# FFN work at later places in its slots, and the product with the inverse norms split over GpSimd and VectorE

**Profiler page.** The page is one execution under the profiler, slowest core; times in us unless marked ns, Lnnn a source line. Parts: engine busy times, 40 slices in busy tenths (PEclk is TensorE's granted clock), DMA queues, the critical chain, the costliest instruction groups (busy, mean ns, idle before and its releaser), DMA issues. The chain is left out here.

```text
span 2093.3 us, 48045 instructions
## 1 busy us (share of the span) xinstructions
PE 1816.2 (87%) x20056; PEld 1043.1 (50%) x20152; DVE 1718.9 (82%) x1739; ACT 1289.6 (62%) x2231; POOL 1400.2 (67%) x627
## 2 busy tenths in 40 slices
PE   5999984577989999889998899998999989999884
PEld 2233322345555556555555555555555555555552
DVE  4788942899888888988898889988998889888943
ACT  0465662455776667667776676666766776667641
POOL 2111003999888688778877778778977888788811
PEclk7699996889999999999999999999999999999997
DMA  2111102000000000000000000000000000000000
GB/s 82 49 54 57 58 15 87 1 2 1 4 29 24 2 2 12 29 4 24 2 12 21 12 24 2 12 7 27 24 1 12 4 29 1 2 12 2 2 1 20
DMA packets 24542, 40.18 MB, mean 19 GB/s; under 512 B 4192, under 2 KB 18784, under 8 KB 23568
## 3 DMA queue, kind: packets, MB, share of 16 engines
q1 hardware_dynamic: 24336, 37.20, 5.7%
HBM read 32.80 MB, written 4.39 MB: 18 GB/s over the span
## 5 line engine op out<-in xcount | busy, mean ns | idle before, releaser
L837 POOL TENSOR_TENSOR rn<-sm,minus_half 128x32 f32<-128x32 f32 x96 | 550.0, 5729 | 8.0
L826 POOL TENSOR_TENSOR rsin<-qk,scaled_tab 128x1024 f32<-128x1024 f32 x192 | 455.1, 2392 | 20.0 <-ACT qk L1069 20.0
L909 PE MATMUL ps_g<-wqk,xs 128*128 128x512 f32 x768 | 408.7, 617 | 28.6 <-DMA wqk<-in_wqk 12.5
L1069 ACT COPY qk<-ps_g 128x512 f32<-128x512 f32 x384 | 227.8, 593 | 282.2 <-PE ps_g L909 244.0
L842 POOL TENSOR_TENSOR Pl<-Pl,rden_l 128x1024 f32<-128x1024 f32 x96 | 184.4, 1920 | 264.5 <-DVE rcos L1200 250.5
L963 PE MATMUL ps_o<-zT,M 128*128 128x256 f32 x1536 | 352.7, 383 | 0.0
L1095 ACT COPY zT<-ps_g 128x512 f32<-128x512 f32 x384 | 197.1, 601 | 228.0 <-PE ps_g L952 228.0
L963 PEld LDWEIGHTS ps_o<-zT,M 128*128 128x128 f32 x1536 | 290.3, 192 | 61.6 <-issue 18.6
L918 PEld LDWEIGHTS ps_g<-ident,rot 128*128 128x128 f32 x1536 | 191.9, 142 | 209.5 <-issue 153.7
L1185 DVE TENSOR_REDUCE ss<-sq 128x32 f32<-128x2048 f32 x96 | 218.5, 2276 | 33.0 <-ACT sq L1076 33.0
L1193 DVE TENSOR_TENSOR rcos<-qk,scaled_tab 128x2048 f32<-128x2048 f32 x96 | 229.0, 2386 | 13.0 <-DVE rot L1207 0.5
(11 more groups left out here) (130 smaller groups left out, 2564.1 us busy)
## 6 DMA issues: line engine op xcount, KB each, us to landing
wqk<-in_wqk SPq DMA_DIRECT2D x6, 1024.0 KB, 5.1
Q<-q_parts SPq DMA_DIRECT2D x48, 96.0 KB
K<-k_parts SPq DMA_DIRECT2D x48, 96.0 KB
scaled_tab<-in_tab SPq DMA_DIRECT2D x24, 128.0 KB, 2.1
wvT<-in_wvT SPq DMA_DIRECT2D x6, 512.0 KB, 4.0
wo<-in_wo SPq DMA_DIRECT2D x6, 512.0 KB, 4.9
w<-in_w SPq DMA_DIRECT2D x6, 341.0 KB, 3.1
q_parts<-part SPq DMA_DIRECT2D x4, 384.0 KB, 2.6
```

Of the source, the lines that this page charges most:

```text
L826: nc.gpsimd.tensor_tensor(r4[:, :, :, e, :], n4[:, :, :, 1 - e, :], sin[:, :, :, e, :].broadcast_to([128, 2, H, DH // 2]), ALU.mult).then_ ...
L837: nc.gpsimd.tensor_tensor(rn[:, T % 2], sm[:], keep.half[:, 0:2 * H], ALU.pow).then_inc(rn_done, 1)
L909: nc.tensor.matmul(bank_g("qk", T, j)[:], xs[:, it % 2, W + 128 * t:W + 128 * t + 128], wqk[:, S * j:S * j + S], start=True, stop=True).th ...
L1069: nc.scalar.copy(qk[:, T % 2, 8 * j:8 * j + 8, :], full_g("qk", T, j)[:].rearrange("p (h d) -> p h d", d=DH)).then_inc(g_free, 1)
```

**Timings so far.**

| what | value |
|---|---|
| median of 3 runs | 2087.05 us (2086.49 to 2099.77) |
| profiled execution, its time beside its span | 2095.1 us, 2093.3 us |
| busy over the span: PE, DVE, ACT, POOL | 1816.2, 1718.9, 1289.6, 1400.2 us |
| busy from 1000 to 2000 us: PE, DVE, ACT, POOL | 911.20, 888.69, 685.83, 799.27 us |
| busy from 420 to 490 us (of 70): PE, DVE, ACT, POOL | 56.69, 66.63, 41.16, 69.67 us |
| granted clock of PE from 1000 to 2000 us, from 420 to 490 us | 0.99, 0.84 |

**Task.**

```python
def attn_layer(x, Wqkv, qs, ksc, Wo):            # B=4, n=512, dim 128, 16 heads of 64
    q, k, v = heads(x @ Wqkv)
    q = l2norm(q) * qs
    k = l2norm(k) * ksc
    q = q * cos * scale + rotate_half(q) * sin * scale
    k = k * cos * inv + rotate_half(k) * sin * inv
    return local_attention(q, k, v) @ Wo         # windows of 32, each sees itself and the one before

def ffn_layer(x, g, bln, W1, b1, W2, b2):
    xn = layernorm(x) * g + bln
    a, gate = jnp.split(xn @ W1 + b1, 2, -1)     # 341 + 341
    return a * gelu(gate) @ W2 + b2

for i in range(6):
    x = attn_layer(shift_tokens(x), ...) + x
    x = ffn_layer(shift_tokens(x), ...) + x
```

**Modification.** In TensorE's loop the FFN's input transposes and output matmuls move from behind the scores to behind the transposes of x, and the third chunk of values moves ahead of the weighing of the inputs. In VectorE's loop the softmax sums come ahead of the FFN's residual and statistics, and the norm product ahead of the second gated product. The norm product of q becomes an operation of GpSimd, behind the softmax normalisation; that of k stays on VectorE. The weights of q and k are loaded in four quarters, each with a semaphore and behind the last matmul that reads it.

```diff
+            def load_qk_weights(layer, j):
+
+                if layer:
+                    sp.wait_ge(g_full, gi["qk", NT * B * layer - 1, j] + 1)
+                sp.dma_start(wqk[:, S * j:S * j + S], a["wqk"][layer][:, S * j:S * j + S]).then_inc(ld_qk[j], 16)
...
-                sp.wait_ge(g_full, gi["qk", NT * last + NT - 1, 3] + 1)
-                load(layer, "wqk")
+                for j in range(4):
+                    load_qk_weights(layer, j)
...
+            def times_q_norms(T):
+                pool.wait_ge(rn_done, T + 1)
+                pool.wait_ge(sum_done, T + 1)
+                if T >= 2:
+                    pool.wait_ge(g_full, gi["qkT", T - 2, 1] + 1)
+                nc.gpsimd.tensor_tensor(rot[:, T % 2, 0:H, :], rcos[:, 0:H, :],
+                                        rn[:, T % 2, 0:H].rearrange("p (h o) -> p h o", o=1).broadcast_to([128, H, DH]), ALU.mult).then_inc(rotq_done, 1)
...
                     normalise(T - 1)
+                if is_tile(T + 2):
+                    times_q_norms(T + 2)
                 if is_tile(T + 3):
                     sin_part(T + 3)
...
             def transpose_qk(T, j):
                 if j == 0:
+                    pe.wait_ge(rotq_done, T + 1)
+                if j == 2:
                     pe.wait_ge(rot_done, T + 1)
...
             for T in SLOTS:
                 if is_tile(T):
                     scores(T)
-                if slot_of(T, 3, 1) is not None:
-                    ffn_in(slot_of(T, 3, 1))
-                if slot_of(T, 2, 2) is not None:
-                    ffn_out(slot_of(T, 2, 2))
                 values, gates = slot_of(T, 1, 2), slot_of(T, 0, 2)
                 if values is not None:
                     ffn_values(values, 0)
...
                         ffn_norm(gates)
                 if is_tile(T):
                     transpose_x(T)
+                if slot_of(T, 3, 1) is not None:
+                    ffn_in(slot_of(T, 3, 1))
+                if slot_of(T, 2, 2) is not None:
+                    ffn_out(slot_of(T, 2, 2))
                 if gates is not None:
                     for k in range(3):
                         ffn_gate(gates, k)
...
                     ffn_values(values, 1)
                 if out_chunk(T):
                     attention_out(*out_chunk(T))
+                if values is not None:
+                    ffn_values(values, 2)
                 if is_tile(T - 1):
                     weigh_inputs(T - 1)
-                if values is not None:
-                    ffn_values(values, 2)
...
-                nc.vector.tensor_tensor(rot[:, T % 2], rcos[:], each(rn[:, T % 2]).broadcast_to([128, 2 * H, DH]), ALU.mult).then_inc(rot_done, 1)
+                nc.vector.tensor_tensor(rot[:, T % 2, H:2 * H, :], rcos[:, H:2 * H, :],
+                                        each(rn[:, T % 2, H:2 * H]).broadcast_to([128, H, DH]), ALU.mult).then_inc(rot_done, 1)
...
                     transpose_p(T - 1)
+                if is_tile(T):
+                    sums(T)
                 if slot_of(T, 2, 2) is not None:
                     ffn_residual(slot_of(T, 2, 2))
                 if slot_of(T, 3, 1) is not None:
                     norm_stats(slot_of(T, 3, 1))
+                if is_tile(T + 2):
+                    times_norms(T + 2)
                 if values is not None:
                     hidden(values, 1)
-                if is_tile(T):
-                    sums(T)
-                if is_tile(T + 2):
-                    times_norms(T + 2)
                 if is_tile(T + 3):
                     times_cos(T + 3)
                     add_sin(T + 3)
```

More of the change, by code:

```diff
@@ L729, in local_layers @@
         s_c, s_init, s_initv = sem("b_const_loaded"), sem("b_init"), sem("b_init_vector")
-        ld = {n: sem("ld_" + n) for n in ("wqk", "scales", "wvT", "wo", "cols", "w1", "w2", "tab")}
+        ld = {n: sem("ld_" + n) for n in ("scales", "wvT", "wo", "cols", "w1", "w2", "tab")}
+        ld_qk = [sem(f"ld_wqk{j}") for j in range(4)]
         g_full, g_free = sem("ps_g_full"), sem("ps_g_free")
@@ L735, in local_layers @@
         sq_done, ss_done, sm_done, rn_done = sem("sq_done"), sem("ss_done"), sem("sm_done"), sem("rn_done")
-        tab_made, cos_done, sin_done, sum_done, rot_done = (sem(n) for n in ("tab_made", "cos_done", "sin_done", "rope_summed", "rot_done"))
+        tab_made, cos_done, sin_done, sum_done, rot_done, rotq_done = (
+            sem(n) for n in ("tab_made", "cos_done", "sin_done", "rope_summed", "rot_k_done", "rot_q_done"))
         s_full, max_done, sub_done, exp_done = sem("scores_done"), sem("max_done"), sem("sub_done"), sem("exp_done")
@@ L762, in load @@
             def load(layer, n):
-                dst = {"wqk": wqk, "scales": scales, "wvT": wvT, "wo": wo, "cols": cols, "w1": w1, "w2": w2}[n]
+                dst = {"scales": scales, "wvT": wvT, "wo": wo, "cols": cols, "w1": w1, "w2": w2}[n]
                 sp.dma_start(dst[:], src(n, layer)).then_inc(ld[n], 16)
+            def load_qk_weights(layer, j):
+                if layer:
+                    sp.wait_ge(g_full, gi["qk", NT * B * layer - 1, j] + 1)
+                sp.dma_start(wqk[:, S * j:S * j + S], a["wqk"][layer][:, S * j:S * j + S]).then_inc(ld_qk[j], 16)
             def load_table(layer, t):
@@ L786, in _ @@
                 load_table(0, t)
-            for n in ("wqk", "wvT", "wo", "cols", "w1", "w2"):
+            for j in range(4):
+                load_qk_weights(0, j)
+            for n in ("wvT", "wo", "cols", "w1", "w2"):
                 load(0, n)
@@ L836, in inverse_norms @@
                     pool.wait_ge(rot_done, T - 1)
+                    pool.wait_ge(rotq_done, T - 1)
                 nc.gpsimd.tensor_tensor(rn[:, T % 2], sm[:], keep.half[:, 0:2 * H], ALU.pow).then_inc(rn_done, 1)
+            def times_q_norms(T):
[5 more added lines that the diff above has]
+                                        rn[:, T % 2, 0:H].rearrange("p (h o) -> p h o", o=1).broadcast_to([128, H, DH]), ALU.mult).then_inc(rotq_done, 1)
             def normalise(T):
@@ L904, in project_qk @@
                 it, t = tile_at(T)
+                if T % (NT * B) == 0:
+                    pe.wait_ge(ld_qk[j], 16 * (it // B + 1))
                 if j == 0:
-                    if T % (NT * B) == 0:
-                        pe.wait_ge(ld["wqk"], 16 * (it // B + 1))
                     pe.wait_ge(xs_done, 2 * (T + 1))
@@ L1192, in times_cos @@
                     dve.wait_ge(rot_done, T)
+                    dve.wait_ge(rotq_done, T)
                 nc.vector.tensor_tensor(rcos[:].rearrange("p (k h) d -> p k h d", k=2), qk[:, T % 2].rearrange("p (k h) d -> p k h d", k=2),
```

**Estimate beforehand.** The prediction took TensorE as nearest its limit, busy 911.2 of 1000 us mid-kernel. If all the savings shortened the path, about 1988 us; it expected half back, so 2045 us, with a range of 2000 to 2092.

**After the run.** Slower: a run takes 7.6% more time than it did.

| | before | after |
|---|---|---|
| median of 4 runs | 2089.06 us (2086.49 to 2099.77) | 2249.08 us (2238.6 to 2264.31) |
| ratio to before | 1 | 1.0761, 95% interval 1.0687 to 1.0835 |
| profiled execution, its time beside its span | 2095.1 us, 2093.3 us | 2264.31 us, 2262.4 us |
| from the first power to the last, over 95 slots | 16.99 us a slot | 18.80 us a slot |

A forecast was written before the change was run, and what follows sets the result against it.

The forecast's parts named there:

- The FFN's later places free TensorE of two waits, 85 us: TensorE's input transposes waiting for ScalarE, output matmuls for VectorE: 3.5 us a sequence removed, about 85 us over 24.
- The weights of q and k by quarters save 14 us: At layer changes: quartered loads remove most of TensorE's 8.5 us wait in three changes, about 14 us over five.
- The product costs GpSimd 1.93 us and frees VectorE of 1.1 us a slot: Norm product: about 1.1 of 2.23 us a slot leaves VectorE; GpSimd gains 1.93 us, going from 13.8 to 15.7.
- Meetings become likelier, in the first slots of a sequence, and take half of the gain: VectorE's two-SBUF-input operations and GpSimd's hold each other up; some 1 us gain a slot becomes 0.4 to 0.5.
- The FFN moves and the split: FFN waits, weight quarters and half the norm product off VectorE: about 1988 us if all shortened the path; half expected.
- The way to be slower: GpSimd's power delayed in every slot as it is early: 0.45 us a slot over today, 2130 us; slower by over 1%: 0.13.
- 17.7 us: GpSimd's slot if the power is always delayed: 13.8 + 1.9 + 1.95 us.

**Why the prediction was wrong.**

The prediction was 2045 us, faster by 2%; the kernel takes 2249 us, slower by 7.6%.

**The main cause.** VectorE's operations with two operands in SBUF and GpSimd's operations wait for each other. After the change they meet in most slots (80 of the 96 powers that make the inverse norms are held up, 13 before), and GpSimd, with one product more, has no idle time left in which to get out of step. With VectorE's three such operations replaced by reductions of the same length, which read one operand and leave out the results, and GpSimd's program unchanged, the kernel took 1980 us. The 269 us between that and 2249 are the price of the meetings. The Trainium skill has this in "SBUF — State Buffer", section "SBUF: two separate sides": VectorE and GpSimd share a pair of ports, and an operation of VectorE with two SBUF inputs and a GpSimd operation that reads SBUF exclude each other. The trace agrees: the 32-element maximum took 2.33 us where VectorE's product ran, and 0.29 us where it didn't. The Trainium skill also has it, in the same section, that whoever starts first holds the ports for the whole instruction; the trace shows this for the products and sums, but not for the power, 5.46 us long, beside which VectorE's products ran undisturbed once it was 0.35 us old. Not all the meetings are new: the kernel before has some at the end of each sequence, where the layer norm's power took 2.09 us in the mean, and 1.01 in the kernel without meetings.

How the time follows the meetings is seen when the kernels with the product of q on GpSimd are put side by side. The excess is what the two halves of the sine part, the maximum and the power take over their 2 x 2.36, 0.29 and 5.46 us of the kernel without meetings, in means from 1000 to 2000 us of the profiled execution:

| kernel with the product of q on GpSimd | excess on GpSimd a slot | median | profiled execution |
|---|---|---|---|
| no meetings (the change, with reductions on VectorE) | 0 us | 1980 us | 1981 us |
| all FFN work and VectorE's order as before | 0.06 + 0.39 + 0.78 = 1.2 us | 2106 us | 2102 us |
| the same, second gated product behind the norm product | 0.25 + 0.92 + 1.05 = 2.2 us | 2135 us | 2151 us |
| as before but for the softmax sums, ahead of residual and statistics | 0.20 + 0.81 + 1.48 = 2.5 us | 2151 us | 2150 us |
| the same, and TensorE's later places | 0.42 + 1.04 + 1.54 = 3.0 us | 2182 us | 2179 us |
| the change | 0.67 + 1.51 + 1.56 = 3.7 us | 2249 us | 2264 us |

**Point by point.**

- *The FFN's later places free TensorE of two waits, 85 us.* The mechanism was right: with the product of q left on VectorE, the first of the two waits fell from 29.2 to 1.0 us between 1000 and 2000 us, and the second, 23.8 us before, was gone. So changed, the kernel became 2% faster, 2052 against 2095 us, about half of the 85. In place of the two, TensorE's transposes of the normalised input waited 17.6 us in that stretch, where they had waited 2.0.
- *The weights of q and k by quarters save 14 us.* Not in the change: TensorE waited 18.6 us for them over the five layer changes, and 12.5 before. On the DMA queue the quarters stand behind the load of the third tile's table, which waits for VectorE's cosine product, so all four are issued together behind it:

```profile
1224.71 0.33 SPq L781 DMA_DIRECT2D scaled_tab<-in_tab  x1
1225.09 1.85 SPq L772 DMA_DIRECT2D wqk<-in_wqk  x4
...
1227.84 2.07 PE L930 MATMUL ps_g<-wqk,xs 128*128 128x512 f32 x2 [5.25 <-DMA wqk<-in_wqk]
```

  They are issued together with the FFN work in its former places too, the product of q on GpSimd, yet there TensorE waited 2.9 us over the five. So what is left of this wait depends on the order of the other work.

- *The product costs GpSimd 1.93 us and frees VectorE of 1.1 us a slot.* Right in size: 1.90 us, and 1.16 us where the product of k runs undisturbed. GpSimd would have had room for it: without the meetings the slot of the changed kernel is 15.8 us long ((1863.3 - 362.3) / 95, first power to last).
- *Meetings become likelier, in the first slots of a sequence, and take half of the gain.* This is the step that failed. They were taken for an occasional toll on an average slot; GpSimd, forecast at 15.7 us a slot, was busy 987.47 / 54 = 18.3. That they begin in the first slot of a sequence was right: with the product of q on GpSimd and the FFN work in its former places, from 700 to 1720 us the power in that slot is held up, every fourth, and no other. What was wrong is that they stay there. They are a state that can keep itself going: GpSimd, late, still has its sine part to do when VectorE comes to the norm product; each then holds the other up, VectorE waits for the normalisation that opens GpSimd's next slot, and both begin it as late as this one. The kernel before has this state too, in its first local slots, at 468.54 - 452.18 = 16.4 us from one normalisation to the next (1.90 + 4.65 + 2.33 + 7.51 us on GpSimd, which is never idle):

```profile
452.18 1.90 POOL L842 TENSOR_TENSOR Pl<-Pl,rden_l 128x1024 f32<-128x1024 f32 x1
...
468.54 1.90 POOL L842 TENSOR_TENSOR Pl<-Pl,rden_l 128x1024 f32<-128x1024 f32 x1
```

  Over the whole of that kernel a slot takes 16.99 us, more than that, so GpSimd catches up; from 550 us to 1750 us none of the 32-element powers of that kernel is held up. With the product of q the same state takes 19.2 us a slot, where the other engines, without meetings, need no more than 15.8, so, as the timelines read, GpSimd catches up only where something holds VectorE back; in the change that is seldom.
- *The FFN moves and the split were added up as if they were separate.* The runs show that they aren't: -2.0% with the FFN moves and q left on VectorE, +0.7% with q on GpSimd and the FFN in its former places, +7.6% together. By the timelines, the waits and FFN operations that stood ahead of VectorE's norm product were what let GpSimd get ahead of it. With the FFN in its former places, in a slot right behind a held-up one, a 2.04 us wait of VectorE and the second gated product pushed the product of k behind GpSimd's maximum, and that slot had no meeting. The change takes out this delay, as well as TensorE's.
- *The way to be slower was named, but priced at 2130 us.* This is the way it went, and it was priced too low: the sum counted the power's 1.95 us alone, while the maximum's 2.0 and the sine part's 0.9 belong to the same state. Its 17.7 us, which hold a share of the layer norm and the tables, compare with a mean slot of 18.80 us in the change; a held-up slot without either is 19.2 us long.

The new waits of ScalarE for the layer norm (107.1 us of 1000) and of TensorE for ScalarE (81.8 us) are consequences: with the change's FFN places and VectorE's three operations replaced by reductions, ScalarE waits 19.0 us. The Trainium skill warns of the deeper fault in "Perfetto Trace Analysis", section "Optimizing Scalar/DVE Operations": moving operations between VectorE and GpSimd may not help, since they share a port. The runs agree: here it cost 0.7% by itself, with the weights by quarters in the same run.

What stays open: how the loss divides over the three FFN moves depends on the order in which they are made (the second gated product's place was worth 67 us in one setting, and in another 28 us that are hardly clear of the spread), and that delays ahead of the norm product are the lever is read from the timelines; no run added such a delay by itself. The quarters of the weights were not run apart. Nor is it divided how much of the loss goes by way of TensorE's granted clock, which was 0.95 in the change and 0.99 before, from 1000 to 2000 us.

**What to carry to other kernels.**

When two engines exclude each other, don't spread the hold-ups over an average slot: look in the trace for a stretch where they are in step, add up the slot there with the change in it, and compare it with what the other engines need; if it is longer, the kernel can stay in that stretch's rhythm. Then look for what ends it: with the product moved and the FFN work left where it was, the hold-up ended after one slot of each sequence over most of the kernel, and with both changes it lasted. Idle time of an engine off the critical path can be what keeps it out of step, and so can a wait that one is about to remove. Two changes to the order of the same engines have to be timed together, since their effects need not add.

**What the runs showed of the hardware.**

- A power on 32 elements a partition excludes VectorE at most near its start: with the product of q on GpSimd and the FFN in its former places, and the power begun at 1192.66 us, VectorE's products with two SBUF operands began at 1193.01 and 1194.38 and took their undisturbed 1.16 and 2.29 us while it ran. In two kernels, products of k that began 0.07 to 0.09 us behind the power took 1.24 to 1.27 us, 0.1 more. Begun 0.13 us behind such an operation instead, the power took 2.0 us longer.
- Reductions ran beside GpSimd without a loss on either side: with VectorE's three operations replaced by them, they took 2.28 us at any place in the slot, 1.19 us with half the elements, and GpSimd's power, 5457 ns in the mean, was 5465 ns at the longest.
- TensorE's granted clock was 0.99 between 1000 and 2000 us before and 0.95 after, with more waits. Behind the 5.25 us wait for weights it was granted 0.50, the lower level of 1.2 GHz, from 1226 to 1232 us, and two projections took 2.07 us; in a slot without such a wait, at 1204.67 us, it was granted 1.00, 2.4 GHz, and two took 1.12 us.
